# Rows scaled and mixed 64 wide before the projection, relays as identity products, and a unit's stages up to its mix in one step

**Trace summary.** One profiled execution on the slowest core, in us unless ns is written; L12 is line 12 of the kernel. 1 busy time (PEld: TensorE's weight loads), 2 busy tenths in 40 slices (PEclk: granted clock), 3 DMA queues, 4 the chain that ended last, 5 costly groups with the idle time before them and its releaser, 6 DMA issues.

```text
span 184.6 us, 5190 instructions
## 1 busy us (share of the span) xinstructions
PE 152.6 (83%) x1778; PEld 115.9 (63%) x1778; DVE 138.4 (75%) x423; ACT 116.1 (63%) x483; POOL 101.1 (55%) x108
## 2 busy tenths in 40 slices
PE   6977984884496665799999877999997799977895
PEld 3644551673385554487998755779985577563794
DVE  2597456576549899987999888979997988993421
ACT  3041562765577969856688995748999864693120
POOL 2787778787777777777777777777740000000000
PEclk9999999999969999999999999999999999999999
DMA  4654243811111111111111111111110000000000
GB/s 126 165 152 153 44 118 111 245 34 23 30 32 21 30 32 23 28 32 25 30 32 28 28 28 28 22 28 28 22 21 0 0 2 4 0 5 0 0 4 0
DMA packets 7882, 8.01 MB, mean 43 GB/s; under 512 B 4091, under 2 KB 4757, under 8 KB 7862
## 3 DMA queue, kind: packets, MB, share of 16 engines
q0 software_dynamic: 3328, 3.41, 9.7%
q1 hardware_dynamic: 4534, 4.34, 8.1%
HBM read 7.74 MB, written 0.00 MB: 42 GB/s over the span
## 4 chain that ended last, share of the span: by engine, by line
DVE 26%; PE 22%; issue 19%; POOL 18%; ACT 10%; DMA 2%; DVEq 1%; SPq 0%; ACTq 0%
POOL emb L367 18%; PE pL L516 7%; DVE pairsT L350 5%; PE pA L487 5%; DVE ss L916 4%; DVE tx L937 4%; DVE y L908 3%; PE pL L513 2%; PE pY L474 2%; ACT sq L685 2%; ACT pairsT L783 2%; DVE extraT L353 1%; DVE wstat L961 1%; DMA emb<-in_tables,rows_sb 1%; DVE tx L928 1%
## 5 line engine op out<-in xcount | busy, mean ns | idle before, releaser
L367 POOL DMA_INDIRECT emb<-in_tables,rows_sb x104 | 100.9, 970 | 34.7 <-issue 30.8
L487 PEld LDWEIGHTS pA<-mix_sb,yn 128*128 128x128 f32 x256 | 39.9, 195 | 11.7 <-DVE yn L900 9.0
L487 PE MATMUL pA<-mix_sb,yn 128*128 128x192 f32 (+4 forms) x256 | 42.3, 310 | 5.5 <-DVE yn L900 5.5
L701 ACT ACTIVATE sq<-y 128x512 f32<-128x512 f32 x32 | 20.1, 627 | 20.3 <-DVE y L908 20.2
L474 PE MATMUL pY<-ws_sb,embT 128*128 128x256 f32 x104 | 28.8, 390 | 2.2 <-ACT embT L677 2.1
L685 ACT ACTIVATE sq<-pY 128x128 f32<-128x128 f32 x104 | 27.2, 278 | 4.2 <-PE pY L474 4.1
L908 DVE SCALAR_TENSOR_TENSOR y<-pA,gs_sb,shift 128x512 f32<-128x512 f32 x32 | 23.5, 735 | 3.1 <-PE pA L487 3.0
L677 ACT ACTIVATE embT<-pT 128x256 f32<-128x256 f32 (+1 forms) x32 | 11.7, 365 | 21.3 <-PE pT L464 21.3
L916 DVE TENSOR_REDUCE ss<-sq 128x16 f32<-128x512 f32 x32 | 21.7, 679 | 2.0 <-ACT sq L701 1.9
L937 DVE TENSOR_TENSOR tx<-y,rstd 128x512 f32<-128x512 f32 x32 | 22.0, 689 | 0.0
L685 ACT ACTIVATION_READ_ACCUMULATOR sq<-pY 128x1 f32 x104 | 22.0, 211 | 0.0
(11 more groups left out here) (100 smaller groups left out, 192.7 us busy)
## 6 DMA issues: line engine op xcount, KB each, us to landing
emb<-in_tables,rows_sb POOLq DMA_INDIRECT x104, 2.5
w_sb<-in_w SPq DMA_DIRECT2D x5, 256.0 KB, 3.2
wl_sb<-in_wl SPq DMA_DIRECT2D x4, 256.0 KB, 3.8
dense_sb<-in_dense SPq DMA_DIRECT2D x1, 512.0 KB, 3.6
w_sb<-in_w SPq DMA_DIRECT2D x1, 512.0 KB, 4.2
wsi_sb<-in_wsi SPq DMA_DIRECT2D x1, 208.0 KB
fold_sb<-in_fold SPq DMA_DIRECT2D x1, 132.0 KB
wd_sb<-in_wd SPq DMA_DIRECT2D x1, 128.0 KB, 4.0
```

What stands on the lines that cost most here:

```text
L367: nc.gpsimd.indirect_dma_start(emb[:, t, :], None, tables[:, :], bass.IndirectOffsetOnAxis(rows_sb[:, c:c + 1], 0)).then_inc(gathered[u], 16)
L487: mm = nc.tensor.matmul(pA[u % 2][:, PROJ * first:PROJ * (first + count)], yn[:, tile, :], mix_sb[:, col // PROJ:col // PROJ + count, :].r ...
L701: act.activation(sq2[:, u % 2], y2[:, u % 2], ACT.Square).then_inc(squared2, 1)
```

**Starting point.**

| what | value |
|---|---|
| time, median of 3 runs | 186.43 us (185.59 to 188.04) |
| profiled execution | 186.37 us, of which span 184.6 us |
| PE busy | 152.6 us (83%), 1778 instructions |
| DVE busy | 138.4 us (75%), 423 instructions |
| ACT busy | 116.1 us (63%), 483 instructions |
| POOL busy | 101.1 us (55%), 108 instructions |
| mean granted TensorE clock | 0.991 |

**Task.**

```python
x = layer_norm(dense_t @ Wd.T, gd, bd)
y = layer_norm(jnp.einsum('bnd,ed->bne', sparse_t, Ws), gs, bs)      # b 512, n 26, d 64, e 128
y = jnp.einsum('bne,pn->bep', y, Wsi)                                # p 32
y = layer_norm(y, gsi, bsi)
y = jnp.swapaxes(y, 1, 2)
T = jnp.concatenate([x[:, None, :], y], axis=1)
Z = jnp.einsum('bnd,bmd->bnm', T, T)
Zflat = Z[:, TRIL_I, TRIL_J]                                         # 528
out = layer_norm(Zflat @ Wl.T, gl, bl) * mask                        # 384 of 512 in use
h = jnp.concatenate([out, r_dense_t], axis=1)
h = jnp.maximum(h @ W_top1 + b_top1, 0.0)
h = jnp.maximum(h @ W_top2 + b_top2, 0.0)
y = h @ W_top3
```

**Modification.** The first norm no longer needs the projected rows. The sum of squares of a projected row e is e G e, with G the product of the centred projection matrix with itself (64 by 64, made once and put twice on the diagonal of a 128 by 128 tile). Stage u multiplies the transposed rows by G (128 columns), `product` and `sum1` on VectorE form the sums, `scale1` scales the 64-wide rows, stage m mixes them, ScalarE copies the mixed columns (`copy_m`), and stage p projects those. A unit is now eight samples of each half of the quarter. The relays become 16 products with columns of the identity for two units (`permute`), followed by one larger and two small copies on ScalarE and one predicated copy on VectorE. Stages t, u and m of a unit stand in the same step, stage p one step later, stage z two steps later. The loop over rounds is written out, each of the 32 units has a semaphore of its own for its gathers, and the gathered rows of all quarters have their own place.

Lines of the diff (removed lines of the stages are left out where they stand in the functions printed above):

```diff
             for q in range(QUARTERS):
                 for u in range(UNITS):
-                    lo, hi = 2 * CHUNKS[u][0], 2 * CHUNKS[u][1]
-                    after(pool, transposed, UNITS * (q - 1) + u + 1)
-                    for t in range(lo, hi):
-                        c = q * TILES + t
-                        nc.gpsimd.indirect_dma_start(
-                            emb[:, t, :], None, tables[:, :],
-                            bass.IndirectOffsetOnAxis(rows_sb[:, c:c + 1], 0)).then_inc(gathered[u], 16)
-
+                    for pair in range(*PAIRS[u]):
+                        for half in range(2):
+                            c = q * TILES + 2 * pair + half
+                            pool.indirect_dma_start(
+                                emb[:, q, pair, D_SPARSE * half:D_SPARSE * (half + 1)], None, tables[:, :],
+                                bass.IndirectOffsetOnAxis(rows_sb[:, c:c + 1], 0)).then_inc(gathered[UNITS * q + u], 16)
...
+            def stage_t(n):
+                q, u = divmod(n, UNITS)
+                lo, hi = PAIRS[u]
+                pe.wait_ge(gathered[n], 32 * (hi - lo))
                 after(pe, embT_ready, n)
...
+                after(pe, prod_ready, n)
+                for k in range(lo, hi):
+                    mm = pe.transpose(pT[:, P * (k - lo):P * (k - lo + 1)], emb[:, q, k, :], eye_sb[:, :])
                 mm.then_inc(transposed, 1)
 
...
+            def stage_u(n):
+                lo, hi = PAIRS[n % UNITS]
                 pe.wait_ge(embT_ready, n + 1)
...
+                if n == 0:
+                    pe.wait_ge(gram_ready, 2)
+                for k in range(hi - lo):
+                    mm = pe.matmul(pT[:, 2 * P + P * k:2 * P + P * (k + 1)], embT[:, n % 2, P * k:P * (k + 1)],
+                                   gram[:, :], start=True, stop=True)
+                mm.then_inc(gram_applied, 1)
+
+            def stage_m(n):
+                q, u = divmod(n, UNITS)
+                pe.wait_ge(scaled, n + 1)
+                if q == 0:
+                    pe.wait_ge(mix_ready, u + 1)
+                after(pe, m_ready, n)
+                for t, first, count, col in MIX[u]:
+                    mm = pe.matmul(
+                        pM[:, PROJ * first:PROJ * (first + count)], embs[:, q % 2, t, :],
+                        mix_sb[:, col:col + count, :].rearrange("p b c -> p (b c)"),
+                        start=t == MIX[u][0][0], stop=t == MIX[u][-1][0], skip_group_check=True)
+                mm.then_inc(mixed, 1)
+
+            def stage_p(n):
+                pe.wait_ge(m_ready, n + 1)
+                after(pe, y2_ready, n)
+                for half in range(2):
+                    rows = slice(D_SPARSE * half, D_SPARSE * (half + 1))
+                    mm = pe.matmul(pA[:, 512 * half:512 * half + HALF_UB * PROJ], ws_sb[rows, :], m_sb[rows, n % 2, :],
+                                   start=True, stop=True)
                 mm.then_inc(projected, 1)
 
...
+            def stage_z(n):
                 pe.wait_ge(t_ready, n + 1)
...
+                pe.wait_ge(x_placed, n // UNITS + 1)
+                if n == 0:
+                    pe.wait_ge(shift_ready, 1)
+                after(pe, cross_copied, n)
+                for i in range(UB):
+                    rows = slice(PROJ * (i % BLOCK), PROJ * (i % BLOCK + 1))
+                    at = CROSS * (i // BLOCK)
+                    mm = pe.matmul(pZ[rows, at:at + CROSS], tx[:, n % RING, i, 1:1 + PROJ], tx[:, n % RING, i, :],
+                                   start=True, stop=True)
+                mm.then_inc(cross_done, 1)
+
+            def permute(part):
+                q, r = divmod(part, PARTS)
+                pe.wait_ge(cross_copied, 2 * part + 2)
+                if part == 0:
                     pe.wait_ge(sx_ready, 1)
...
+                after(pe, upper_ready, part)
+                for b4 in range(BLOCK):
+                    for j in range(LANES):
+                        lo, hi = 0 if j == 0 else 1, PERM if j == LANES - 1 else PERM - 1
+                        mm = pe.matmul(
+                            pX[PROJ * j:PROJ * (j + 1), PG * (PERM * b4 + lo):PG * (PERM * b4 + hi)],
+                            eye_sb[:, PROJ * b4:PROJ * (b4 + 1)],
+                            crossed[:, q, r, LANE_Q * j + lo:LANE_Q * j + hi, :].rearrange("p c g -> p (c g)"),
+                            start=True, stop=True)
+                mm.then_inc(permuted, 1)
 
...
+            def step(s):
+                if s < ALL:
+                    stage_t(s)
+                if 0 <= s - 1 < ALL:
+                    stage_p(s - 1)
+                if 0 <= s - 2 < ALL:
+                    stage_z(s - 2)
+                if part_at(s) is not None:
+                    permute(part_at(s))
+                if s < ALL:
+                    stage_u(s)
+                for q, (lo, hi) in quarters_at(s, LINKS):
+                    link(q, lo, hi)
+                if (q := quarter_at(s, Z_STEP)) is not None:
+                    transpose_z(q)
+                for q, (lo, hi) in quarters_at(s, TOP1_DENSE):
+                    top1_dense(q, lo, hi)
+                for q, (lo, hi) in quarters_at(s, TOP1):
+                    top1(q, lo, hi)
+                if (q := quarter_at(s, TOP2)) is not None:
+                    top2(q)
+                if (q := quarter_at(s, TOP3)) is not None:
+                    top3(q)
+                if s == 0:
                     transpose_x()
...
+                if s == 1:
                     sum_x()
...
+                if 1 <= s <= len(FOLDS):
                     prepare_link(*FOLDS[s - 1])
...
+                if s < ALL:
+                    stage_m(s)
...
             def finish():
-
-                for when, lo, hi in TOP1:
-                    if when > LAST_STEP:
-                        top1(LAST - 1, lo, hi)
-                link(LAST, 0, PAIR_TILES)
                 top1_dense(LAST, 0, K1)
+                link(LAST, -1, PAIR_TILES)
                 transpose_z(LAST)
-                top2(LAST - 1)
                 for k in range(KZ):
                     if k < HZ_ON_ACT:
                         pe.wait_ge(hz_ready, LAST + k + 1)
                     else:
                         pe.wait_ge(hz_by_dve, k - HZ_ON_ACT + 1)
                     for c in range(K1):
-                        mm = nc.tensor.matmul(TOP1_BANKS[c][:, 0:QB], w1_sb[:, k, P * c:P * (c + 1)], hz[:, k, :],
-                                              start=False, stop=k == KZ - 1, skip_group_check=True)
+                        mm = pe.matmul(top1_out(LAST, c), w1_sb[:, k, P * c:P * (c + 1)], hz[:, k, :],
+                                       start=False, stop=k == KZ - 1, skip_group_check=True)
                         if k == KZ - 1:
                             mm.then_inc(top1_done, 1)
-                top3(LAST - 1)
                 for k in range(K1):
...
+            def copy_m(n):
+                act.wait_ge(mixed, n + 1)
+                after(act, projected, n - 1)
+                act.activation(m_sb[:, n % 2, :], pM[:, 0:HALF_UB * PROJ], ACT.Copy).then_inc(m_ready, 1)
+
+            def square2(n):
                 act.wait_ge(y2_ready, n + 1)
                 after(act, summed2, n - 1)
...
+            def root2(n):
                 act.wait_ge(summed2, n + 1)
                 after(act, rstd2_ready, n - 1)
...
+                act.activation(std2[:, n % 2], ss2[:, n % 2], ACT.Sqrt, bias=eps[:, :],
                                scale=1.0 / PROJ).then_inc(std2_ready, 1)
 
...
+            def copy_cross(n):
+                q, u = divmod(n, UNITS)
+                at = UG * (u % 2)
                 act.wait_ge(cross_done, n + 1)
...
+                act.activation(crossed[:, q, u // 2, :, at:at + UG].rearrange("p c g -> p g c"),
+                               pZ[:, 0:UG * CROSS].rearrange("p (g c) -> p g c", c=CROSS), ACT.Copy).then_inc(cross_copied, 1)
+
+            def copy_lower(part):
+                q, r = divmod(part, PARTS)
+                act.wait_ge(permuted, part + 1)
+                act.activation(part_columns(q, r, 0, PAIR_TILES), permuted_slots(1, 1 + PAIR_TILES), ACT.Copy)
+                extra = part_columns(q, r, LANE_Q, SLOTS)
+                act.activation(extra[0:PROJ], permuted_slots(0, 1)[0:PROJ], ACT.Copy)
+                act.activation(extra[X_ROWS:P], permuted_slots(PERM - 1, PERM)[X_ROWS:P],
+                               ACT.Copy).then_inc(lower_ready, 1)
 
...
+            def step(s):
+                if s < ALL:
+                    copy_embT(s)
+                if 0 <= s - 2 < ALL:
+                    copy_cross(s - 2)
+                if 0 <= s - 1 < ALL:
+                    square2(s - 1)
+                if part_at(s) is not None:
+                    copy_lower(part_at(s))
+                if s == 0:
                     root_x()
...
+                if s < ALL:
+                    root1(s)
```

(257 more changed lines are left out.)

569 lines of the change are left out of this document (187 added, 382 removed).

**Predicted.** One unit's whole chain inside each in-order TensorE step was taken to bound the kernel: 35 us more over 32 steps, about 14 us given back, some 21 us more in sum, so 207 us, between 192 and 221 us.

**After the run.** Slower: a run takes 17.2% more time than it did.

The changed kernel took 221.38 us (median of 10 runs, 217.54 to 225.19), the kernel before 187.97 us (10 runs, 185.59 to 190.09). The ratio is 1.172, with a 95% interval from 1.164 to 1.181: slower, by about 32 us. The median of all ten lies 0.4 us above the end of the predicted range, the 219.6 us inside it.

The account below looks back on a forecast made before the run.

Parts of the forecast that it names:

- its last term: Kernel's end: shorter way from last unit's mix to link, no third-quarter MLP left, gives back about 14 us.
- A step costs about 5.5 us, against 4.4: TensorE's steps: one unit's chain within a step gives 5.2 or 4.9 us, every second step 6.1, mean about 5.5.
- 35 us over 32 steps: All steps together: 1.1 us more each than before, adding 35 us over 32 steps.
- Products of two 64-row halves cost 0.9 us: Stage p in a step with two pairs: priced at 0.9 us, as two 256-column products took about 1.0.
- The counter case: Whole kernel: operations overlap better, steps keep the gathers' 4.1 us, end at 168 us; faster by over 2% had chance 0.11.

Follow-up runs that it names:

- the second of these orders: Against the changed kernel: mix moved to the next step and TensorE's step reordered to t, m, u, p, z, permute; 203.31 us, ratio 1.079 to the kernel before.

**Why the prediction was right on the direction and low on the size.**

The prediction was slower, 207 us between 192 and 221; measured were 219.6 us against 187.3, a ratio of 1.172 (221.4 against 188.0 with every execution counted). So the loss was 32 us where 21 were forecast.

The main cause of the outcome is the one forecast: all stages of a unit up to its mix stand in one step, and TensorE runs its program in order, so it can't begin the next unit before it has waited for VectorE's product, sum, reciprocal and scaling. Moving the mix alone to the next step, with no operation less, took the kernel from 219.6 to 202.5 us. That is 17 of the 32 us lost, and it holds the little clock that came back by itself (0.94 to 0.96, against 0.92 to 0.93). What made the forecast low is its last term, the 14 us to be given back, of which 2 came.

Step by step:

- "A step costs about 5.5 us, against 4.4": near it at full clock. With products of zeros in TensorE's waits, which kept the clock at 0.992, the 31 steps took 5.3 us each; without them six steps from 110.30 to 143.39 us took 5.5 and seven from 159.50 to 196.42 us took 5.3. But the sum has errors that partly cancelled. It had 0.5 us in every second step for ScalarE's copy of fresh pair products ahead of the permute. The trace has no such wait: stage z (the pair products) runs from 110.19, the permute from 110.47 us, as it works on units whose copy was made a step ago. And it had no term for ScalarE's copy of the mixed columns ahead of stage p (their projection), which does stand in the chain: 0.38 us, of which the transpose hides a part, so that TensorE waited 8.4 us for it in all; done twice, it cost 12 to 13 us over the kernel. The mix was priced at 0.6 us and took 0.85 a unit at full clock (27.1 us over 32 units), and VectorE's product, sum and scaling of two pairs took 0.42 us each, not 0.36 to 0.37. The other norm's sum was priced at its full 0.68 us and ScalarE's square root, which lies beside it, at nothing: together they put 0.5 us between the unit's own sum and the reciprocal (112.75 to 113.26 us).
- "35 us over 32 steps": the number was met, by luck. At full clock the steps cost 28.0 us more than before, 0.9 us each and not 1.1. The rest is a term that the prediction didn't have, TensorE's clock: filling the waits with products of zeros gave 6 to 7 us (213.0 against 219.6), so the steps cost some 35 us, an estimate from 28.0 and 6.6. In the profiled execution, of 224.4 us, the clock was 12.1 us and the steps 40.1. The prediction took every matmul at full clock and did not ask what the idle windows that it forecast itself would do to it, though the trace of the kernel before had a sign: a granted clock of 0.66 from 50 to 55 us, behind waits of 2.6 and 2.7 us. In the changed kernel it was 0.58 from 40 to 85 us, most of that at the lower of the two levels (1.2 GHz). By the Trainium skill, page "TensorE: Matmul & The Clock Gate", section "HAM oscillation — how this bites in real kernels", waits between groups of products can throttle TensorE again, so that the next group starts at the lower clock. The trace agrees in that, with 0.50 in steps whose mix waits 1.7 to 2.1 us for VectorE, and 1.00 in the same steps once the waits are filled.
- "About 14 us given back by a shorter way to the link and no MLP of the third quarter at the end": this step failed. The start gave 1.0 us, and from the last unit's first operation of the second norm to the end it was 27.3 us before and 26.2 after, 1.1 us. The link began 9.1 us behind that operation, against 10.1 before. The permute and its copies are shorter than the last relays were, but the last permute stood some 1.4 us behind the third quarter's second layer, which is still there (200.35 to 202.34 us), and then the link some 1.5 us behind the last quarter's dense products. From the link on it was 17.2 us before and 17.1 after. Before, the dense products and what was left of the third quarter's MLP stood for the most part in TensorE's wait for the last norm, so there was little to give back by leaving them out, and the granted clock was 1.00 from 170 to 180 us. After, TensorE had nothing there: it waited 2.31 us, the clock was 0.83 from 210 to 220 us in the profiled execution, and the first layer's products took 4.4 us (213.41 to 217.78) instead of 2.8 (176.39 to 179.16). With the mix moved a step later the same products ran at full clock in 2.8 us and the whole tail took 24.6 us, so the clock is 1.6 us of the 12 that failed to come.
- "Products of two 64-row halves cost 0.9 us": they took 0.70 us, where two 128-row products of 256 columns had taken 1.03. By the Trainium skill, page "TensorE: Matmul & The Clock Gate", section "Part 3: Packing small matmuls — row/col tiling", products on different rows of the array can overlap; the 0.70 us fit that, and no run here isolates it.
- The counter case, 168 us with steps at the gathers' pace of 4.1 us, didn't come: even with the mix moved the last steps took 4.96 us.

What is left after the mix is moved, 15 us over the kernel before, is not settled. By the profiles its steps take 152.4 us against 137.6, the first unit reaches its second norm 3.1 us later, and the tail is 2.7 us shorter. Candidates with numbers: TensorE has more work (at nearly full clock, mix, projection, stage u and permute are 81.8 us busy against 71.1 us for mix and projection before), and it waits 18 to 22 us for copies by ScalarE, whichever of two orders was tried. With the permute's products doubled in the second of these orders the kernel took 5 to 7 us more for 9.3 us of added busy time, so work counts in part.

**What to carry to other kernels.**

Before stages are fused into one step, write down for one unit the list of engine changes between the first and the last operation that an in-order engine has in that step; their sum is the shortest step, however short each operation has become. The 22.5 us of busy time saved on ScalarE here didn't keep the kernel from losing 32 us, while moving one stage to the next step gave half of them back with no work saved. When a forecast has TensorE waiting in every step, price its later products at the lower clock too, or fill the waits. And before work is booked as saved at the end, look whether it stood in a wait there: what fills a wait gives nothing back when it goes.

**What the hardware showed that was not expected.**

TensorE's clock stayed at the lower level for tens of microseconds in a stretch where TensorE was still busy 32.4 of 45 us and the longest wait ahead of its products was 2.11 us (three times). Here it is in one step of that stretch (timeline, start us, us, idle before):

```profile
61.28 1.22 PE L435 MATMUL pT<-gram,embT 128*128 128x128 f32 x4
...
64.61 1.33 PE L446 MATMUL pM<-mix_sb,embs 128*128 128x160 f32 x4 [2.11 <-DVE embs L886]
```

The same two groups took 0.71 and 0.76 us at full clock (111.12 and 113.94 us). Products of zeros, 192 columns wide, five ahead of each mix up to 70 us and two ahead of the next, turned a clock of 0.58 into 1.00 over it. In the whole kernel they took 26.2 us of TensorE's time and made it 6 to 7 us faster.
